# Residual sums and the final shift row by accumulating DMAs in DRAM; two raw weight buffers; another order on ScalarE and VectorE

### What is the reference?

```python
# x: (8, 1024, 512), time_emb = cond: (8, 512); all float32
tp = (silu(time_emb) @ Wt + bt)[:, None, :]
shift_msa, scale_msa, gate_msa, shift_mlp, scale_mlp, gate_mlp = split(tp, 6)
h = layernorm(x, g1, be1) * (1 + scale_msa) + shift_msa
x = x + gate_msa * attention(h)                 # Wproj, bproj inside
h = layernorm(x, g2, be2) * (1 + scale_mlp) + shift_mlp
x = x + gate_mlp * (gelu(h @ W1 + b1) @ W2 + b2) # 512 -> 2048 -> 512
scale, shift = split(quantized(cond) @ quantized(w_proj).T + b_proj, 2)
out = rmsnorm(x) * rms_weight * (1 + scale) + shift
```

### What does the change do?

GpSimd's tensor operations of the 7 pairs are dropped. In their place it issues DMAs: x is copied to `sum_dram`, and the gate bias, the gated attention and (after the rows were read once) the second gate bias are added there by DMAs with an accumulating operation, 2 MB each for a sequence; `out` is filled with the shift row, and each finished tile of 256 KB is added to it. Chunks 0 and 1 keep their row sums on GpSimd. The store of the sums by SyncE is gone, as `sum_dram` holds them. Raw W1 blocks have two buffers and are loaded two steps ahead; the 7 blocks are split in groups of 2, 2, 2 and 1 where they were 3, 2 and 2. In a step ScalarE evicts the first sum before it makes the last weight groups, and VectorE likewise; the products 5 and 6 change places and their waits are separated. Scratch for the transposed rows moves from `y_out` to `rows3`. Left out of the diff are names of semaphores, the waits that follow from the new counts, and the start of the pairs, which follows the same pattern.

```diff
-    GROUPS = ((0, 3), (3, 5), (5, 7))
+    GROUPS = ((0, 2), (4, 6), (2, 4), (6, 7))
+    BLOCK_OF = (0, 1, 4, 5, 2, 6, 3)
...
-        def raw_blocks(group, count=None):
-            at, size = ((0, 3), (0, 2), (2, 2))[group]
-            return raw_w1[:, int(group > 0), at:at + (count or size), :]
+        sum_pair = nc.alloc_sbuf_tensor_at("sum_pair", [P, 2, HB * P], fp32,
+                                           offset=places["gate1_bias"])
+        sum_last = s3("sum_last", [P, 1, HB * P])
+
+        def raw_blocks(Q, group):
+            return (raw_w1[:, Q % 2, 0:2, :], sum_pair[:, :, :], raw_w1[:, Q % 2, 2:4, :],
+                    sum_last[:, :, :])[group]
...
-        x1_dram = nc.dram_tensor("x1_rows", (NC, P, TT, D), fp32, kind="Internal").ap()
+        sum_dram = nc.dram_tensor("residual_sum", (B, L, D), fp32, kind="Internal").ap()
+        fours_dram = nc.dram_tensor("rows_in_fours", (3, B, 4, D), fp32, kind="Internal").ap()
...
-            if q == 2:
-                store_y(sp, first - 1, 0)
-                store_y(sp, first - 1, 1)
-            if Q + 1 < NR * NQ:
-                sp.wait_ge(dve_wlo, 3 * Q + 3)
-                load_raw(sp, Q + 1)
-            if q == 0 and more:
-                sp.wait_ge(pool_x1, 4 * ahead)
-                load_gate1_bias(sp, r + 2)
-                sp.wait_ge(pool_bias, ahead)
-                load_bias_row(sp, r + 2)
-            elif q == 2:
-                store_y(sp, first - 1, 2)
-                store_y(sp, first - 1, 3)
-            elif q == 3:
-                sp.wait_ge(pool_out, TT * first)
-                load_rows_023(sp, r + 1)
-                load_x1_again(sp, first)
+            if Q + 2 < NR * NQ:
+                sp.wait_ge(dve_wlo, 4 * Q + 4)
+                load_raw(sp, Q + 2)
+            if q == 4:
                 if more:
                     store_blocks(sp, ahead)
-            elif q == 4 and more:
-                sp.wait_ge(a_x1_out[0], X1_0 + 16 * (r + 2))
-                load_x_ahead(sp, ahead + 1)
-                sp.wait_ge(a_blocks[0], BLOCKS0 + 64 * (r + 2))
-                load_gated_ahead(sp, ahead + 1)
-            elif q == 6 and more:
-                store_blocks(sp, ahead + 1)
+                    load_rows(sp, ahead + 1)
+                sp.wait_ge(dve_out, TT * first)
+                load_rows3_again(sp, r + 1)
+                load_x1_again(sp, first)
             elif q == 7 and more:
-                sp.wait_ge(a_x1_out[1], X1_0 + 16 * (r + 2))
+                sp.wait_ge(a_blocks[1], BLOCKS0 + 64 * (r + 2))
+                load_features(sp, ahead)
                 load_features(sp, ahead + 1)
...
+        def load_rows(sp, c):
             b, half = divmod(c, NCH)
-            sp.dma_start(ahead_rows(c), t["x"][b, half * CH:(half + 1) * CH, :]
+            if c == 3:
+                sp.wait_ge(dve_out, TT)
+            elif c % 2:
+                sp.wait_ge(dve_row2, TT * (c - 2))
+            sp.wait_ge(a_added, ADDED0 + 32 * b)
+            sp.dma_start(ahead_rows(c), sum_dram[b, half * CH:(half + 1) * CH, :]
                          .rearrange("(t p) d -> p t d", p=P)).then_inc(a_x1[half], 16)
...
-        def store_x1(sp, c):
-            sp.wait_ge(pool_bias, c + 1)
-            sp.dma_start(x1_dram[c, :, :, :], ahead_rows(c)).then_inc(a_x1_out[c % 2], 16)
-
...
-            pe.wait_ge(act_whi, 3 * Q + 3)
-            pe.wait_ge(dve_wlo, 3 * Q + 3)
+            pe.wait_ge(act_whi, 4 * Q + 4)
+            pe.wait_ge(dve_wlo, 4 * Q + 4)
+            pe.wait_ge(act_other, 5 * Q + 2)
+            pe_sum(pe, Q, 5, BANK_Z)
             pe.wait_ge(dve_out_c, 3 * Q + 2)
-            pe_sum(pe, Q, 5, BANK_Z, 6)
-            pe_sum(pe, Q, 6, X, 5)
+            pe_sum(pe, Q, 6, X)
 
...
-            if Q:
-                act_weights_high(act, Q, 2)
-
             act.wait_ge(pe_sums, 7 * Q + 1)
             act.wait_ge(dve_glo, n - 1)
             act.activation(natural(g_full[0][:, :]), permuted(X), ACT.Copy).then_inc(act_other, 1)
             if Q == 0:
                 act_term_high(act, 0, 5)
                 act_term_high(act, 0, 6)
-                act_weights_high(act, 0, 2)
+            act_weights_high(act, Q, 2)
+            act_weights_high(act, Q, 3)
+
+            act.wait_ge(pe_sums, 7 * Q + 3)
+            if q:
+                act.wait_ge(a_hidden_out[1], OUT0 + 16 * Q)
+            act.activation(natural(work[1][:, :]), permuted(BANK_Z), ACT.Copy).then_inc(act_other, 1)
 
             act.wait_ge(dve_out_c, 3 * Q + 1)
             act.wait_ge(pe_down, (n - 2) * TT)
             act.activation(g_parts[n % 3][:, 0, :], g_full[0][:, :], ACT.Gelu, bias=low)
             act.activation(g_full[0][:, :], g_full[0][:, :], ACT.Gelu, bias=low).then_inc(act_ghi, 1)
-
-            if q == 1:
...
-            if Q:
-                dve_weights_low(dve, Q, 2)
             dve_sum_low(dve, Q)
             if Q == 0:
                 dve_mix_fourth(dve, 0)
                 dve_term_low(dve, 0, 5)
                 dve_term_low(dve, 0, 6)
-                dve_weights_low(dve, 0, 2)
+            dve_weights_low(dve, Q, 2)
+            dve_weights_low(dve, Q, 3)
             if q == 1:
                 dve_quad_low(dve, n - 1, g_full[1][:, :])
             dve_quad_low(dve, n, g_full[0][:, :])
-            if q == 2:
+            if q == 3:
                 dve_finish_third(dve, prior, 2)
                 dve_finish_third(dve, prior, 3)
-            elif q == 5 and more:
-                dve_stats_mlp(dve, ahead + 1, (0, 1))
             if Q + 1 < NR * NQ:
                 dve_weights_sums(dve, Q + 1)
 
...
-                elif 7 <= j < 7 + TT:
-                    dve_finish_third(dve, c, j - 7)
+                elif j in (7, 8, 11, 12):
+                    dve_finish_third(dve, c, (7, 8, 11, 12).index(j))
...
-        def pool_ahead_part(pool, c, k):
...
-                                   gate1_bias[:, :].unsqueeze(1).to_broadcast([P, TT // 2, D]),
-                                   ALU.add).then_inc(pool_x1, 1)
...
-                pool.wait_ge(pool_x1, 4 * c + half + 1)
-                pool.tensor_tensor(o, o, ahead_blocks(c)[:, at, :], ALU.add).then_inc(pool_x1, 1)
+        def in_fours(rows):
...
+        def pool_copy_x(pool, b):
+            if b > 1:
+                pool.wait_ge(a_bulk, copied(b) - 16)
+            pool.dma_start(out=in_fours(sum_dram[b]), in_=in_fours(t["x"][b])
+                           ).then_inc(a_bulk, 16)
+
+        def pool_add_gate_bias(pool, b):
+            pool.wait_ge(a_bulk, copied(b))
+            pool.dma_start(out=in_fours(sum_dram[b]), in_=row_in_fours(0, b, L // 4),
+                           accum_op=ALU.add, max_dma_last_dim=8192).then_inc(a_added, 16)
+
+        def pool_add_gated(pool, b):
+            pool.wait_ge(a_added, ADDED0 + 32 * b - 16)
+            pool.dma_start(out=in_fours(sum_dram[b]), in_=in_fours(gated_dram[b]),
+                           accum_op=ALU.add, max_dma_last_dim=8192).then_inc(a_added, 16)
+
+        def pool_add_row2(pool, b):
+            for e in range(2):
+                pool.wait_ge(a_x1[e], 16 * (b + 1))
+            pool.dma_start(out=in_fours(sum_dram[b]), in_=row_in_fours(1, b, L // 4),
+                           accum_op=ALU.add, max_dma_last_dim=8192).then_inc(a_row2, 16)
+
+        def pool_fill_out(pool, b):
+            rows = L if b < B - 1 else L - CH
+            pool.wait_ge(a_bulk, filled(b) - 16)
+            pool.dma_start(out=in_fours(out[b, 0:rows, :]), in_=row_in_fours(2, b, rows // 4)
+                           ).then_inc(a_bulk, 16)
+
+        def pool_add_y(pool, c, n):
+            b, half = divmod(c, NCH)
+            at = half * CH + n * P
+            k = c * TT + n
+            pool.wait_ge(dve_out, k + 1)
+            pool.wait_ge(a_bulk, filled(b))
+            pool.dma_start(out=out[b, at:at + P, :], in_=y_out[k % 2][:, :],
+                           accum_op=ALU.add).then_inc(a_y[k % 2], 16)
 
...
-        def pool_finish_third(pool, c, n):
-            k = c * TT + n
-            pool.wait_ge(dve_out, k + 1)
-            y = y_out[k % 2]
-            pool.tensor_tensor(y[:, :], y[:, :], rows3[:, 3, :], ALU.add).then_inc(pool_out, 1)
...
             for r in range(NR):
-                ahead = 4 + 2 * r
                 more = r + 1 < NR
+                if r + 3 < B:
+                    pool_copy_x(pool, r + 3)
+                    pool_add_gate_bias(pool, r + 3)
+                    pool_add_gated(pool, r + 3)
+                for n in range(TT):
+                    pool_add_y(pool, 1 + 2 * r, n)
                 if more:
-                    for k in range(4):
-                        pool_ahead_part(pool, ahead, k)
+                    pool_fill_out(pool, r + 2)
+                    pool_add_row2(pool, r + 2)
                 for n in range(TT):
-                    pool_finish_third(pool, ahead - 3, n)
-                if more:
-                    pool_bias_row(pool, ahead)
```

(115 more changed lines are left out.)

108 lines of the change are left out of this document (46 added, 62 removed).

### Where does the old version spend its time?

The page is one execution under the profiler, slowest core; times in us unless marked ns, Lnnn a source line. Parts: engine busy times, 40 slices in busy tenths (PEclk is TensorE's granted clock), DMA queues, the critical chain, the costliest instruction groups (busy, mean ns, idle before and its releaser), DMA issues.

```text
span 3798.5 us, 51379 instructions
## 1 busy us (share of the span) xinstructions
PE 3644.2 (96%) x17870; PEld 2569.5 (68%) x17870; DVE 2887.0 (76%) x4766; ACT 2060.1 (54%) x3708; POOL 1977.4 (52%) x635
## 2 busy tenths in 40 slices
PE   8999999999999999999999999978989899999899
PEld 6788875556656566565656658767777777777787
DVE  6677668888888888988988853576767676777764
ACT  3222226667676666667667664355454545454553
POOL 1000117999999999999999976421212121222200
PEclk9999999999999999999999999999999999999999
DMA  8787866776677767777677743334444444444432
GB/s 284 251 268 232 259 219 137 157 165 155 152 165 170 166 151 159 160 174 161 151 164 158 171 115 125 123 115 159 146 160 154 151 155 148 155 153 156 147 117 100
DMA packets 352318, 627.31 MB, mean 165 GB/s; under 512 B 30546, under 2 KB 155474, under 8 KB 332226
## 3 DMA queue, kind: packets, MB, share of 16 engines
q1 hardware_dynamic: 333916, 491.91, 43.8%
q0 software_dynamic: 18144, 132.13, 16.9%
HBM read 313.44 MB, written 176.32 MB: 129 GB/s over the span
## 4 chain that ended last, share of the span: by engine, by line
PE 72%; DVE 8%; issue 7%; POOL 5%; ACT 4%; DMA 3%; SPq 1%; POOLq 0%; DVEq 0%; ACTq 0%
PE psum L786 11%; PE psum L1349 11%; PE psum L1363 11%; PE psum L645 5%; PE psum L647 5%; PE psum L646 5%; PE psum L1394 4%; PE psum L2193 4%; PE psum L2195 4%; PE psum L2199 4%; POOL probs_round L1628 4%; DMA raw_w<-in_W 2%; DVE h_lo L2627 2%; PE psum L1377 2%; PE psum L2226 2%
## 5 line engine op out<-in xcount | busy, mean ns | idle before, releaser
L1168 DVE TENSOR_REDUCE max_part<-psum 128x1 f32<-128x512 f32 x2048 | 1270.0, 679 | 69.2 <-PE psum L786 68.8
L1628 POOL TENSOR_TENSOR probs_round<-probs_round,probs_round 128x2048 f32<-128x2048 f32 x189 | 886.7, 4692 | 106.2 <-PE psum L1363 86.5
L1349 PE MATMUL psum<-q_stack,k_stack 128*128 128x512 f32 x2048 | 768.0, 401 | 0.7 <-ACT probs L1495 0.5
L786 PE MATMUL psum<-k_stack,q_stack 128*128 128x512 f32 x2048 | 754.9, 399 | 0.7
L1495 ACT ACTIVATE probs_round<-psum 128x512 f32<-128x512 f32 x1024 | 539.1, 606 | 330.0 <-PE psum L1349 327.1
L1495 ACT ACTIVATE probs<-psum 128x512 f32<-128x512 f32 x1024 | 544.6, 606 | 219.7 <-PE psum L1349 205.0
L1628 POOL TENSOR_TENSOR probs_round<-probs_round,probs 128x2048 f32<-128x2048 f32 x124 | 571.2, 4607 | 9.7
L786 PEld LDWEIGHTS psum<-k_stack,q_stack 128*128 128x128 f32 x2048 | 383.7, 188 | 187.9 <-DVE max_part L1168 113.3
L1349 PEld LDWEIGHTS psum<-q_stack,k_stack 128*128 128x128 f32 x2048 | 384.3, 188 | 153.0 <-issue 59.3
L2226 PE MATMUL psum<-w_both,h_hi 128*128 128x512 f32 x784 | 321.6, 410 | 111.5 <-DVE work L2672 51.8
L2199 PE MATMUL psum<-w_hi,g_parts 128*128 128x512 f32 x1024 | 401.8, 392 | 2.4 <-DVE g_parts L2633 2.1
(11 more groups left out here) (251 smaller groups left out, 5899.6 us busy)
## 6 DMA issues: line engine op xcount, KB each, us to landing
probs<-probs POOLq DMA_DIRECT2D x126, 1024.0 KB, 7.6
qk_parts<-qk_out SPq DMA_DIRECT2D x128, 512.0 KB, 4.3
k_stack<-qk_parts SPq DMA_DIRECT2D x96, 512.0 KB, 6.9
q_stack<-qk_parts SPq DMA_DIRECT2D x192, 256.0 KB, 5.5
raw_w<-in_W SPq DMA_DIRECT2D x112, 256.0 KB, 3.1
hidden<-work SPq DMA_DIRECT2D x112, 256.0 KB, 2.1
v_rows<-v_out SPq DMA_DIRECT2D x64, 256.0 KB, 3.6
v_group<-v_rows SPq DMA_DIRECT2D x32, 512.0 KB, 10.0
```

Source lines behind the costliest of these rows:

```text
L786: pe.matmul(psum[:, bank, :], q_stack[u % 3][0:P, h, i * P:(i + 1) * P], k_stack[G % 2][0:P, h, kh * CH:(kh + 1) * CH], start=True, stop=T ...
L1168: dve.reduce_max(max_part[:, n:n + 1], psum[:, TURNS[at.turn][0], :], AX.X).then_inc(dve_smax, 1)
L1349: pe.matmul(psum[:, ST[n % 3], :], k_stack[G % 2][0:P, h, kt * P:(kt + 1) * P], q_stack[u % 3][0:P, h, :], start=True, stop=True).then_inc ...
L1628: pool.tensor_tensor(total[:, :, :], total[:, :, :], probs(u, kt)[:, :, :], ALU.add).then_inc(pool_sum, 1)
```

### How fast was the old version?

| what | value |
|---|---|
| time, median of 3 runs | 3800.03 us (3798.71 to 3801.34) |
| the profiled execution: its own time | 3800.26 us |
| its span in the profile | 3798.5 us |
| busy over the span | PE 96%, DVE 76%, ACT 54%, POOL 52% |
| granted TensorE clock, mean | 0.989 of full |
| HBM | read 313.44 MB, written 176.32 MB |

### What was predicted before the run?

The prediction took TensorE, fed by everything else, to bound the pairs, with its waits on other engines as the possible gain. It summed 3800 - 58 (waits gone) + 8 (late DMAs) = 3750 us, range 3708 to 3798.

### Did it help?

New time over old: 0.9834, so faster.

The changed kernel takes 3733.01 us (median of 4 runs, 3729.15 to 3751.34) against 3799.37 us before: a ratio of 0.9834, with a 95% interval of 0.9818 to 0.985, so 66 us faster. Its profiled execution has a span of 3727.3 us.

A forecast was written before the change was run, and what follows sets the result against it.

The forecast's parts named there:

- VectorE was held up by GpSimd's additions: In the pairs, GpSimd's additions slow VectorE's long operations; without them VectorE regains about 51 us in the low-part weight group.
- TensorE's 39.4 us of waits: TensorE's recorded waits on the work tile from 2,750 us on; 30 us of them were expected to go.
- 58 us of TensorE's waits: Expected gain over all pairs, from 50 us: 30 on the work tile, 10 on g_full, 10 of the rest.
- ceiling of 85 to 95 us: Most that any gain could reach: TensorE's 77.5 us of waits, scaled from 1,048 us to the pairs' whole stretch.
- the waits it named: TensorE's waits from 2,750 us on, nearly all at a weight-sum product's start: 39.4 + 15.4 + 14.1 + 8.6 = 77.5 us.
- term for the new order on ScalarE: ScalarE evicts g_full before the weight groups, so 10 of TensorE's 15.4 us of waits on it go.
- new split into four weight groups: The fourth weight group costs VectorE and ScalarE a fixed part each, which slack takes up.
- The prediction gave them 8 us: Charge against the gain for hidden tiles and rows that land late because of the DMAs: 8 us.
- amount of DMA: Four 2 MB transfers and the output's tiles cost some 60 to 75 us of DMA for each pair of about 165 us.
- named way to a slower kernel: Bulk transfers delay hidden tiles in each pair's second half: 15 us each, 105 against 58 won, 3847 us; chance of slower 0.14.

### Why was the prediction right, and where its terms were off?

The main cause of the 66 us: GpSimd's additions no longer hold VectorE (57 us in the eight-step stretches of six pairs, measured with these additions alone cut), and the raw weight blocks no longer come late (TensorE lost 29 us to them at the ends of these stretches before, and 41 us once the additions were cut), while the new DMAs take back 27 us ahead of the first pair and at least 21 us in the steps. These amounts come from different kernels and do not add up exactly.

**Held: VectorE was held up by GpSimd's additions.** The prediction read this from operations of 4119 ns with a median of 693 ns. It is the larger part of the gain: with the additions of the old kernel cut to one element of each row, and all else old, the kernel took 3729.27 us against 3800.45 us, and the eight steps of pairs 0 to 5 became 57 us shorter, of 873.5 us; with unread additions put back into the changed kernel it took 3781.09 us instead of 3733.01 us, and the steps became 58 us longer. That the two amounts agree so closely is chance, as the unread additions fell on other operations of VectorE and also shifted DMAs. A wait for GpSimd's results was not what held VectorE: before, from 2,750 us on, it waited for one once, 2.3 us.

**Missed: what the second raw buffer does.** The prediction's sum had no term for it. Before, the raw blocks of a step were loaded one step ahead into the one buffer, behind other entries of SyncE's list. The prediction put TensorE's 39.4 us of waits on VectorE's `work` tile, from 2,750 us on, down to slow operations of VectorE; some 23 of them stood at the ends of five pairs, where VectorE itself had waited 5.9 to 7.4 us for a raw block. With GpSimd's additions cut TensorE still lost 41 us there over six pairs. In the changed kernel one raw buffer alone costs the whole gain: 3799.93 us, a ratio of 0.999 to before. The gain is therefore that of two parts together: additions off GpSimd, and raw blocks loaded two steps ahead, which also lets them land late under the new traffic.

**Under-sized: the gain.** The prediction let 58 us of TensorE's waits go, of a ceiling of 85 to 95 us. All the waits it named went: 77.5 us from 2,750 us on are now none, and the steps of pairs 0 to 5 became 96.8 us shorter even after the new waits, so the ceiling itself was too low. Two readings of the trace were short: the pairs' whole stretch is 1,315 us, which scales the 77.5 us to 97, and a pair took some 188 us, not 165. Counted as what the distance of two matmul starts exceeds its usual 0.227 us, TensorE's gaps in these steps were 157 us before and are 62 us after, which is all but 2 of the 96.8 us. Part of these gaps is the clock. Behind the longer waits some matmuls started 0.43 us apart; in the kernel before, for example, two matmuls started 2.5 us apart at 2895.5 us, and from 2898.5 to 2901.0 us the granted clock was 0.50, the lower of its two levels (1.2 GHz). There were 134 such matmuls before and 57 after, which cost some 27 and 12 us, so about 15 us of the gain is the clock, which fell less often as the waits went.

The term for the new order on ScalarE held as far as the runs show. Counted from 2,450 us on, TensorE waited 21.7 us for the first sum (`g_full`) before, 10.3 us with the additions cut and the old order kept, and not at all in the changed kernel with one raw buffer. The new split into four weight groups was not tested by itself.

**Under-sized too: the DMAs.** The prediction gave them 8 us. The amount of DMA was judged well (60 to 75 us for each pair were forecast; the software queue's busy share went from 16.9% of 3798.5 us to 28.1% of 3727.3 us, which is 405 us more, or 58 us for each of 7; SyncE's queue lost 139 us at the same time, so the net is 38), but not what waits for it. The queues of the kernel after:

```profile
q1 hardware_dynamic: 318340, 441.50, 40.9%
q0 software_dynamic: 34880, 222.31, 28.1%
```

The first price is 27.3 us ahead of pair 0. SyncE's store of the turned rows, then ScalarE's first use of them, in the kernel after:

```profile
2438.28 21.07 SPq L2043 DMA_DIRECT2D turned_rows<-blocks_early  x4
...
2494.54 2.93 ACT L2333 ACTIVATE xn<-xn,ln_shift,ln_scale 128x512 f32<-128x512 f32 x4 [35.36 <-DMA xn<-turned_rows]
```

ScalarE waited 5.8 us at this place before the change. The DMA view of that stretch, 2,436 to 2,466 us, in the kernel after (a share of 16 engines at the queues' end, then microseconds to landing), and the same store in the kernel before:

```profile
q0 software_dynamic: 697, 7.02, 81.2%
q1 hardware_dynamic: 3382, 1.68, 20.5%
...
turned_rows<-blocks_early SPq DMA_DIRECT2D x4, 256.0 KB, 24.2
```

```profile
turned_rows<-blocks_early SPq DMA_DIRECT2D x4, 256.0 KB, 3.9
```

A store that took 3.9 us takes 24.2 us while GpSimd's queue holds 81% of the engines' time. The Trainium skill (DMA: Bandwidth & Descriptors, Queues, rings and completion order) says that each DMA engine goes round its queues and takes a whole packet from one before it turns to the next. These rows are in keeping with that: GpSimd's queue has some 10 KB to a packet (7.02 MB in 697), SyncE's some 0.5 KB (1.68 MB in 3382). The packets' order itself is not in these rows. With GpSimd's transfers held back until these rows were in place, the gap went, pair 0 started 17.8 us earlier, and the raw blocks were held up in their stead: the kernel took 3724.16 us.

The second price is inside the steps, above all at the sixth step of each pair, where TensorE's gaps sum to some 39 us over pairs 0 to 5. ScalarE in the third pair of the kernel after:

```profile
2939.84 0.60 ACT L2387 ACTIVATE work<-psum 128x512 f32<-128x512 f32 x1 [6.83 <-DMA hidden<-work]
...
2946.06 0.60 ACT L2399 ACTIVATE work<-psum 128x512 f32<-128x512 f32 x1 [4.41 <-DMA hidden<-work]
```

ScalarE may not overwrite a hidden tile that is still on its way to DRAM. Such stores land in 3.8 us in the median, 2.1 us before, and the longest take over 10 us. With the fill of the output and the second gate bias cut to 64 rows of 1024, the gaps at the sixth step shrank to some 12 us, the steps of pairs 0 to 5 became 21.2 us shorter, and the kernel took 3696.43 us. So these bulk DMAs are one cause. What is left at the sixth step points to SyncE's own list: the change gathered stores and loads there, two loads of 1 MB among them, right in front of two hidden tiles, which landed 9.9 and 9.0 us after their issue in the third pair of that run although no 2 MB transfer of GpSimd ran. That a more even list would save this was not shown.

**Where the named way to a slower kernel went.** It expected the loads of hidden tiles in the second half to stall by 15 us for each pair. That half, where only the second product runs, is unchanged, at about 44 us. The stores in the eight steps and the start of the first pair were hit instead.

So the direction came from the right mechanism, while 3750 us came close partly by luck, through two errors of opposite sign: too little gained, too little paid.

### What carries over to other kernels?

Work on GpSimd that nobody waits for can still set the pace: compare the median and the maximum of VectorE's operations with two SBUF inputs, and look whether GpSimd is busy under the long ones. When such work is moved to bulk DMAs, price the small transfers that will share the engines with them, by which wait ends last and not by bytes, and give those a further buffer first. Look also at what the issuing engine's own list puts right in front of them. A change of two parts can look like the merit of one: take out each alone.

### What did the runs show of the hardware?

- An accumulating DMA from DRAM to DRAM took about a quarter longer here than a plain one, each beside other traffic: sums of 2048 KB landed in 15.2 and 15.5 us in the median, the copy of x in 12.6 us and the fill of the output in 12.2 us.
- Under GpSimd's additions an operation of VectorE with one tensor read from SBUF can be slow as well. In the kernel with the unread additions, first beside an idle GpSimd and then beside a busy one:

```profile
2742.63 0.99 DVE L2547 TENSOR_SCALAR rows<-x,moments,inv_std 128x512 f32<-128x512 f32 x2
...
2760.01 3.29 DVE L2547 TENSOR_SCALAR rows<-x,moments,inv_std 128x512 f32<-128x512 f32 x2
```

- SyncE's issue of four stores took 21.07 us while GpSimd's queue was loaded, 2.84 us when GpSimd's bulk transfers were held back, and 2.83 us before the change: crowded DMAs can stop the list of the engine that issues, and all that stands behind in it.
